# Graph layer on one core: tables of the one-hots moved from PSUM to SBUF, a ring of three pairs of banks for builds and gather sums

## The chip, the cores and the metric

The kernel runs on one core of one Trainium2 chip. The metric is the device time of one execution in microseconds (us); of the kernel before, the median of three runs is 2331.22 us (2329.91 to 2331.32).

## The reference

12500 nodes with 128 features, 400000 edges sorted by destination, two types of edges. Each edge carries its source's features through the linear layer of its type, the messages are summed by destination, the node's own linear layer is added, then relu, the residual and a layer norm:

```
Xs = X[src]
msg = where(edge_types == 0, Xs @ W_data.T + b_data, Xs @ W_control.T + b_control)
agg = segment_sum(msg, dst, num_segments=12500)
out = layernorm(x + relu(agg + (x @ W_self.T + b_self)), axis=-1)
```

## The kernel before

The sums are taken over x before the weights: for each node and each type, the sum of the sources' rows and the number of edges. Two paths do this side by side.

The dense path takes the nodes below 5632 in 88 blocks of 64. Of each block's edges, VectorE makes one-hots of sources (`hot_p`, `hot_q`, `make_onehots`, L1097) by comparing a table of numbers with the edges' keys, and TensorE multiplies them into counts of (source, node) (`build`, L620, in PSUM tensors `build_ps`, two pairs of banks, one for each half z of a batch). ACT copies the counts to SBUF as `cnt` (`evacuate`, L824), and TensorE multiplies `cnt` by all of x, held in SBUF as three 16-bit parts (`apply`, L638): 98 matmuls for a block, in eight steps. VectorE sums the three parts (`post`).

The gather path takes the edges from tile 1395 on in 173 pairs of groups. GpSimd gathers 10 times 128 rows of x by index, each by one indirect DMA (L551), into `rows`, 20 slots, which are two pairs. VectorE makes one-hots of the edge's place in a window of nodes (`hot`, `make_hot`, L1003), and TensorE sums the rows (`gather_sums`, L606, into `sum_ps`). ACT copies the sums to `sg` (`take_sums`, L816), TensorE turns them, VectorE adds them to `acc` (`add_sums`).

Everything is ordered by steps: each engine's program walks through the same list of steps s, and in each does what is due, in an order written out by hand. Step s of TensorE holds, in this order: the sums of a pair (every fourth step, with four such places left free), a build, a transpose or an output (`misc`), an eighth of a block's apply. VectorE makes the one-hots three steps ahead, and eight slots hold four batches. GpSimd gathers a pair once the pair two before it has been summed, and within a pair waits at three points for builds (`QUARTER`, L44 and L545), so that the gathers spread over the four steps. The prologue (lists of edges, splits of x, dense keys) runs beside the first steps.

The one-hot tables (`table_p`, `table_q`, and `HOT` for the gather path) lie in a PSUM bank of their own, `const_ps` (L284, L291 to L296, filled at L994 to L1000); `sum_ps` has another bank. A build waits for the copy two builds before (L626), the sums for the copy of the last sums (L610), the first build for all lists to be out of the banks (L628).

Of the kernel before, what the change touches and what calls it, by code (L numbers as in the profile page):

```python
# [8 lines left out]
F32 = mybir.dt.float32  # L9
# [7 lines left out]
P = 128  # L17
# [24 lines left out]
FIRST_X = 5  # L42
DKCH = 11
QUARTER = (0, 0, 0, 1, 1, 2, 2, 2, 3, 3)  # L44

# [3 lines left out]
def gnn_resnorm(nc, x, src, dst, etype, w_data, b_data, w_ctrl, b_ctrl, w_self, b_self, out):  # L49
# [95 lines left out]
    def dkeys_at(s):  # L145
        return s - 3 if 3 < s < DKCH + 3 else None

    job, jobs = {}, 2
    for s in range(STEPS):
# [16 lines left out]
    with ctx:  # L166
# [19 lines left out]
        hot_p = sb("hot_p", [P, 8, P, 2], BF16)  # L186
        hot_q = sb("hot_q", [P, 8, 2 * XBLOCKS, 2], BF16)
        src_t = sb("src_t", [P, GROUPS * GT], I32)
        key_t = sb("key_t", [P, GROUPS * GT])
# [61 lines left out]
        def region(b0, nb, dt):  # L251
# [31 lines left out]

        const_ps = psum("const_ps")  # L284
        build_ps = [psum(f"build{i}", 2 * WIDE) for i in range(2)]
        apply_ps = psum("apply_ps")
        sum_ps = psum("sum_ps")
        misc = psum("misc")
        end_ps = [build_ps[1][:, 0:D], build_ps[1][:, WIDE:WIDE + D], build_ps[0][:, WIDE:WIDE + D],
                  apply_ps[:, 0:D]]  # L290
        HOT = slice(0, 2 * WIN)  # L291
        TABLES = slice(2 * WIN, 2 * WIN + P + 2 * XBLOCKS)
        tables = const_ps[:, TABLES].bitcast(BF16).rearrange("p (w r) -> p w r", r=2)
        table_p, table_q = tables[:, 0:P, :], tables[:, P:P + 2 * XBLOCKS, :]
        twice = start_hot[:, :, :].rearrange("p k n -> p (k n)").bitcast(BF16)[:, 0:2 * (P + 2 * XBLOCKS)].rearrange(
            "p (w r) -> p w r", r=2)  # L296

# [10 lines left out]
        dve_step = sem("dve_step")  # L308
        act_step = sem("act_step")
        lists_ready = sem("lists_ready")  # L310
# [263 lines left out]
        def _(pe):  # L574
# [31 lines left out]
            def gather_sums(ps):  # L606

                pe.wait_ge(hot_ready, ps + 1)
                if ps:
                    pe.wait_ge(sg_ready, ps)  # L610
                for i in range(2 * GT):
                    g, j = i % 2, i // 2
                    slot = (2 * GT * ps + i) % SLOTS
                    pe.wait_ge(gathered[slot], 16 * (ps // AHEAD + 1))
                    part, st = slice(64 * g, 64 * g + 64), g * GT + j
                    last = pe.matmul(sum_ps[part, 0:D + 1], hot[:, ps % 3, st, :], rows[:, slot, 0:D + 1],  # L616
                                     start=(j == 0), stop=(j == GT - 1))
                last.then_inc(rows_used, 1)

            def build(n):  # L620

                pe.wait_ge(onehot_ready, n + 1)
                for z in range(2):
                    j = 2 * n + z
                    if j >= 2:
                        pe.wait_ge(evacuated, j - 1)  # L626
                    if n == 0:
                        pe.wait_ge(lists_stored, 2 * len(LISTS))  # L628
                    for i in range(2):
                        slot = (2 * n + z) % 8  # L630
                        for h in range(2):
                            half = slice(64 * h, 64 * h + 64)
                            o = WIDE * h + 2 * XBLOCKS * i
                            last = pe.matmul(build_ps[z][:, o:o + 2 * XBLOCKS], hot_p[half, slot, :, i],  # L634
                                             hot_q[half, slot, :, i], start=True, stop=True)
                    last.then_inc(built, 1)

            def apply(k, c):  # L638

                if c == 0:  # L640
                    pe.wait_ge(evacuated, 16 * (k + 1))
                    if k:
                        pe.wait_ge(posted, k)
                    if k == 0:
                        pe.wait_ge(wt_ready, 1)
                b0, b1 = XBLOCKS * c // 8, XBLOCKS * (c + 1) // 8
                if k == 0:
                    pe.wait_ge(x3_ready, -(-b1 // XB))
                for b in range(b0, b1):
                    last = pe.matmul(apply_ps[:, 0:385], cnt[:, k % 2, b, :], x3[:, b, 0:385],  # L650
                                     start=(b == 0), stop=(b == XBLOCKS - 1))
                if c == 7:
                    last.then_inc(applied, 1)
# [26 lines left out]
            def turn_ends():  # L680

                pe.wait_ge(end_loaded, 16 * TAIL)
                pe.wait_ge(evacuated, 2 * BATCHES)
                for j in range(TAIL):
                    r = ends[j].r
                    last = pe.transpose(build_ps[0][:, P * j:P * j + r], end_x[0:r, j, :], ident[0:r, 0:r])
                last.then_inc(end_turned, 1)
# [66 lines left out]
            with pe.If(general > 0):  # L754
                with pe.Fori(0, TILES) as t:
# [5 lines left out]
                    with pe.Fori(0, WINDOWS) as w:  # L761
                        pe.wait_ge(late_hot_ready, t * WINDOWS + w + 1)
                        pe.matmul(sum_ps[:, 0:LW], late_msg, late_hot, start=True, stop=True
                                  ).then_inc(late_summed, 1)
# [16 lines left out]
        def _(act):  # L781
# [34 lines left out]
            def take_sums(ps):  # L816

                act.wait_ge(rows_used, ps + 1)
                act.activation(sg[:, ps % 2, :], sum_ps[:, 0:D + 1], ACT.Copy).then_inc(act_step, 1)  # L819
                act.wait_ge(act_step, ps + 1)  # L820
                act.activation(zg[:, ps % 2, :], t_mask[:, 0, :], ACT.Copy,  # L821
                               scale=sg[:, ps % 2, D:D + 1]).then_inc(sg_ready, 1)

            def evacuate(n):  # L824
# [6 lines left out]
                for z in range(2):  # L831
                    act.wait_ge(built, 2 * n + z + 1)
                    c0 = 8 * (2 * (n % 8) + z)
                    o = cnt[:, k % 2, :, c0:c0 + 8].rearrange("p b (h m) -> p b h m", h=2)
                    i = build_ps[z][:, :].rearrange("p (h c) -> p h c", h=2)[:, :, 0:4 * XBLOCKS]
                    act.activation(o, i.rearrange("p h (m b) -> p b h m", b=XBLOCKS), ACT.Copy  # L836
# [103 lines left out]
        def _(dve):  # L940
# [52 lines left out]
            dve.wait_ge(iota_done, 5)  # L993
            dve.tensor_copy(const_ps[:, HOT], hot_i[:, :])  # L994
            twice_p, twice_q = twice[:, 0:P, :], twice[:, P:P + 2 * XBLOCKS, :]
            for r in range(2):
                dve.tensor_copy(twice_p[:, :, r], iota_q[:, 0:P])
                last = dve.tensor_single_scalar(twice_q[:, :, r], iota_q[:, :], 1.0, ALU.add)
            step(last)
            dve.tensor_copy(const_ps[:, TABLES], twice.rearrange("p w r -> p (w r)").bitcast(F32))  # L1000
            step(dve.tensor_copy(iota_n[:, :], iota_i[:, :]))

            def make_hot(ps):  # L1003
# [5 lines left out]
                elif 2 * ps % P == 0:  # L1009
                    dve.wait_ge(lists_stored, 2 * (2 * ps // P + 1))  # L1010
                keys = key_t[:, 2 * GT * ps:2 * GT * ps + 2 * GT]
                dve.tensor_tensor(hot[:, ps % 3, :, :],  # L1012
                                  const_ps[:, HOT].unsqueeze(1).to_broadcast([P, 2 * GT, 2 * WIN]),
                                  keys.unsqueeze(2).to_broadcast([P, 2 * GT, 2 * WIN]),
# [273 lines left out]
            with dve.If(general > 0):  # L1288
# [7 lines left out]
                with dve.Fori(0, TILES) as t:  # L1296
# [18 lines left out]
                    with dve.Fori(0, WINDOWS) as w:  # L1315
# [6 lines left out]
                        nodes_w = acc_all[:, bass.ds(w * LW, LW)]  # L1322
                        dve.tensor_tensor(nodes_w, sum_ps[:, 0:LW], nodes_w, ALU.add).then_inc(late_added, 1)
                        dve.wait_ge(late_added, t * WINDOWS + w + 1)
# [29 lines left out]
```

## Time and profile before

| | |
|---|---|
| time, median of 3 runs | 2331.22 us |
| profiled execution, its own time | 2331.19 us |
| its span, first to last instruction | 2329.3 us |
| TensorE busy (matmuls) | 2267.2 us, 97% |
| VectorE (DVE) busy | 1172.8 us, 50% |
| ScalarE (ACT) busy | 1301.0 us, 56% |
| GpSimd (POOL) busy | 1686.8 us, 72% |
| granted TensorE clock, mean | 0.997 |

Engines run at the same time, so their busy times don't add up to the span. TensorE's busy time is of pipelined matmuls. A gather on GpSimd is only the issuing of its DMA; the time between two of them that the profile puts down to nothing else is called issue. SP issues the plain DMAs. An idle engine matters only where another waits for it.

### The profile page before, as it was taken

What the parts mean: (1) busy time and instruction counts of PE and PEld (TensorE: products, weight loads), DVE (VectorE), ACT (ScalarE), POOL (GpSimd) and SP (SyncE); (2) the same over time, 40 slices, a digit from 0 to 9 for tenths busy, and PEclk for the clock granted to TensorE, in tenths of its full rate; (3) what the DMA queues carried; (4) which work ended last, traced back from release to release, by engine and by line L of the source; (5) the groups of instructions that cost most, each with busy time, mean ns of one, the idle gap of its engine ahead of it and who ended that gap; (6) DMA issues with size and microseconds to landing.
All of it is one profiled execution on the core that took longest, in us unless ns stands there. A gap on an engine that the chain in (4) does not pass through costs nothing.

```text
span 2329.3 us, 51022 instructions
## 1 busy us (share of the span) xinstructions
PE 2267.2 (97%) x19386; PEld 1381.3 (59%) x19386; DVE 1172.8 (50%) x3714; ACT 1301.0 (56%) x2319; POOL 1686.8 (72%) x1785
## 2 busy tenths in 40 slices
PE   3799999999999999999999999999999999999998
PEld 2466666666666666666666566566666666665665
DVE  8644544445454554455455445445545545454442
ACT  6555555555555555555555555555555555555553
POOL 6677776777777776777777777677777777677771
PEclk9999999999999999999999999999999999999999
DMA  8422221222222222222222222122222222222220
GB/s 216 112 58 60 59 64 52 61 61 61 60 60 64 58 64 53 58 61 59 62 61 63 60 62 60 50 62 60 61 61 62 60 62 60 58 56 59 61 61 22
DMA packets 111897, 149.30 MB, mean 64 GB/s; under 512 B 35060, under 2 KB 82227, under 8 KB 111649
## 3 DMA queue, kind: packets, MB, share of 16 engines
q0 software_dynamic: 57472, 117.82, 19.5%
q1 hardware_dynamic: 54177, 28.15, 4.4%
q8 instruction: 159, 2.61, 0.5%
q14 instruction: 89, 0.73, 0.1%
HBM read 137.03 MB, written 8.81 MB: 63 GB/s over the span
## 4 chain that ended last, share of the span: by engine, by line
PE 95%; DVE 2%; DMA 1%; issue 1%; SPq 1%; DVEq 0%; ACT 0%
PE apply_ps L650 61%; PE build L634 13%; PE sum_ps L616 9%; PE misc L659 2%; PE misc L700 2%; PE misc L678 1%; PE misc L703 1%; PE misc L701 1%; PE misc L702 1%; PE misc L665 1%; DMA key_dram<-fin 1%; PE misc L658 1%; PE misc L592 1%; PE misc L664 0%; DMA x<-in_edge_type 0%
## 5 line engine op out<-in xcount | busy, mean ns | idle before, releaser
L551 POOL DMA_INDIRECT rows<-in_x,src_t x1730 | 1642.8, 950 | 580.7 <-issue 498.8
L650 PE MATMUL apply_ps<-x,cnt 128*128 128x385 bf16 x8624 | 1543.2, 327 | 2.1 <-DVE sd L1174 2.1
L836 ACT ACTIVATE cnt<-build 128x784 bf16<-128x784 f32 x1408 | 1079.0, 818 | 550.1 <-PE build L634 550.0
L650 PEld LDWEIGHTS apply_ps<-x,cnt 128*128 128x128 bf16 x8624 | 847.7, 100 | 529.2 <-issue 34.7
L1152 DVE TENSOR_TENSOR acc_deg<-misc,acc_deg 2x32 f32 x346 | 61.9, 179 | 712.9 <-PE misc L659 584.3
L634 PE MATMUL build<-hot_q,hot_p 64*128 64x196 bf16 x5632 | 373.8, 250 | 19.9 <-ACT cnt L836 19.2
L1107 DVE TENSOR_TENSOR hot_q<-const_ps,key_pq 128x784 bf16<-128x784 bf16 x704 | 391.6, 556 | 0.0
L634 PEld LDWEIGHTS build<-hot_q,hot_p 64*128 64x128 bf16 x5632 | 206.0, 95 | 223.8 <-issue 205.8
L1107 DVE TENSOR_TENSOR hot_p<-const_ps,key_pq 128x512 bf16<-128x512 bf16 x704 | 292.0, 415 | 33.0 <-DVE acc L1154 20.7
L819 ACT ACTIVATE sg<-sum_ps 128x129 f32<-128x129 f32 x173 | 48.2, 279 | 421.4 <-PE sum_ps L616 410.7
L616 PE MATMUL sum_ps<-rows,hot 128*64 128x129 f32 x3460 | 232.8, 280 | 0.7 <-DMA rows<-in_x,src_t 0.7
L616 PEld LDWEIGHTS sum_ps<-rows,hot 128*64 128x64 f32 x3460 | 189.8, 137 | 56.4 <-issue 55.3
L1179 DVE SCALAR_TENSOR_TENSOR y_sb<-misc,x_u 128x128 f32<-128x128 f32 (+3 forms) x105 | 30.7, 292 | 258.8 <-PE misc L703 253.8
L1012 DVE TENSOR_TENSOR hot<-const_ps,key_t 128x640 f32<-128x640 f32 x173 | 141.1, 815 | 0.0
L1154 DVE TENSOR_TENSOR acc<-misc,acc 128x64 f32 x346 | 78.0, 225 | 0.6 <-issue 0.6
L659 PE MATMUL misc<-ident,sg 128*128 128x128 f32 x173 | 57.3, 331 | 0.0
L821 ACT ACTIVATE zg<-t_mask,sg 128x2 f16<-128x2 f32 x173 | 51.2, 296 | 5.7
L531 POOL DMA_INDIRECT key_raw<-key_dram,key_at x44 | 41.6, 946 | 15.2 <-issue 13.1
L869 ACT ACTIVATE out_sb<-y_sb,shift,rstd 128x128 f32<-128x128 f32 (+3 forms) x105 | 51.2, 487 | 0.4 <-DVE shift L1192 0.4
L700 PE MATMUL misc<-w_t,x_t 128*128 128x128 f32 (+3 forms) x210 | 49.9, 319 | 0.1
L1174 DVE TENSOR_REDUCE sd<-apply_ps 128x128 f32<-128x384 f32 x88 | 48.5, 551 | 0.0
L1173 DVE TENSOR_TENSOR zd<-t_mask,apply_ps 128x2 f16<-128x2 f32 x88 | 13.8, 157 | 55.6 <-PE apply_ps L650 55.6
(176 smaller groups left out, 951.6 us busy)
## 6 DMA issues: line engine op xcount, KB each, us to landing
rows<-in_x,src_t POOLq DMA_INDIRECT x1730
cnt<-in_x SPq DMA_DIRECT2D x13, 448.0 KB, 4.8
x_u<-in_x SPq DMA_DIRECT2D x43, 64.0 KB
out<-out_sb SPq DMA_DIRECT2D x43, 64.0 KB
key_dram<-fin SPq DMA_DIRECT2D x12, 196.5 KB, 2.4
x_u<-in_x SPq DMA_DIRECT2D x40, 53.5 KB
out<-out_sb SPq DMA_DIRECT2D x40, 53.5 KB
win_i<-in_dst SPq DMA_DIRECT2D x22, 64.0 KB
```

The source lines that it names most:

```text
L551: pool.indirect_dma_start(out=rows[:, slot, 0:D], out_offset=None, in_=x, in_offset=bass.IndirectOffsetOnAxis(ap=src_t[:, col:col + 1], ax ...
L616: last = pe.matmul(sum_ps[part, 0:D + 1], hot[:, ps % 3, st, :], rows[:, slot, 0:D + 1], start=(j == 0), stop=(j == GT - 1))
L634: last = pe.matmul(build_ps[z][:, o:o + 2 * XBLOCKS], hot_p[half, slot, :, i], hot_q[half, slot, :, i], start=True, stop=True)
L650: last = pe.matmul(apply_ps[:, 0:385], cnt[:, k % 2, b, :], x3[:, b, 0:385], start=(b == 0), stop=(b == XBLOCKS - 1))
L659: pe.transpose(misc[:, 0:P], sg[:, ps % 2, 0:D], ident[:, :]).then_inc(misc_full, 1)
L700: pe.matmul(o, x_t[:, i % 2, 0:v.r], w_t[:, 0, :], start=True, stop=False)
L821: act.activation(zg[:, ps % 2, :], t_mask[:, 0, :], ACT.Copy, scale=sg[:, ps % 2, D:D + 1]).then_inc(sg_ready, 1)
L836: act.activation(o, i.rearrange("p h (m b) -> p b h m", b=XBLOCKS), ACT.Copy).then_inc(evacuated, 1)
L1012: dve.tensor_tensor(hot[:, ps % 3, :, :], const_ps[:, HOT].unsqueeze(1).to_broadcast([P, 2 * GT, 2 * WIN]), keys.unsqueeze(2).to_broadcast ...
L1107: last = dve.tensor_tensor(to[:, z:z + 2, :, :], table.unsqueeze(1).to_broadcast([P, 2, w, 2]), keys.unsqueeze(2).to_broadcast([P, 2, w, 2 ...
L1152: dve.tensor_tensor(dw, misc[0:2, P + 32 * g:P + 32 * g + 32], dw, ALU.add)
L1154: dve.tensor_tensor(aw, misc[:, 64 * g:64 * g + 64].rearrange("p (t w) -> p t w", t=2), aw, ALU.add).then_inc(acc_step, 1)
```

## The change

The bank of the tables and the bank of the gather sums go. `build_ps` has three pairs of banks, not two. Builds and gather sums take turns in one ring of three: `sum_entry` and `build_entry` number them in TensorE's order, and entry e uses pair e mod 3 and waits until entry e - 3 has been copied out, by the one semaphore `evacuated`, which both ACT copies now raise. The three tables become SBUF tensors (`hot_t`, `tables`), and the copy into PSUM at L1000 goes. TensorE's wait for all lists moves from the first build to the first gather sum.

```diff
--- before.py
+++ after.py
@@ -41,6 +41,7 @@
 XB = 7
 FIRST_X = 5
 DKCH = 11
+BUFFERS = 3
 QUARTER = (0, 0, 0, 1, 1, 2, 2, 2, 3, 3)
 
 Unit = namedtuple("Unit", "n0 r turn out dense buf c0")
@@ -145,6 +146,16 @@
     def dkeys_at(s):
         return s - 3 if 3 < s < DKCH + 3 else None
 
+    sum_entry, build_entry = {}, {}
+    for s in range(STEPS):
+        if s in gather_at:
+            sum_entry[gather_at[s]] = len(sum_entry) + len(build_entry)
+        if batch_at(s) is not None:
+            for z in range(2):
+                build_entry[2 * batch_at(s) + z] = len(sum_entry) + len(build_entry)
+    ENTRIES = len(sum_entry) + len(build_entry)
+    assert max(gather_at) < TURN_END and len(sum_entry) == PAIRS and len(build_entry) == 2 * BATCHES
+
     job, jobs = {}, 2
     for s in range(STEPS):
         here = [k for k, f in (("keys", keys_at), ("ptr", ptr_at), ("sums", sums_at),
@@ -185,6 +196,8 @@
         hot = sb("hot", [P, 3, 2 * GT, 2 * WIN])
         hot_p = sb("hot_p", [P, 8, P, 2], BF16)
         hot_q = sb("hot_q", [P, 8, 2 * XBLOCKS, 2], BF16)
+        hot_t = sb("hot_t", [P, 2 * WIN])
+        tables = sb("tables", [P, P + 2 * XBLOCKS, 2], BF16)
         src_t = sb("src_t", [P, GROUPS * GT], I32)
         key_t = sb("key_t", [P, GROUPS * GT])
         off_i = sb("off_i", [1, GROUPS], I32)
@@ -281,19 +294,12 @@
         late_part = acc[:, 1, 0, 2 * D:3 * D]
         iota_late = acc[:, 1, 1, 0:LW].bitcast(I32)
 
-        const_ps = psum("const_ps")
-        build_ps = [psum(f"build{i}", 2 * WIDE) for i in range(2)]
+        build_ps = [psum(f"build{i}", 2 * WIDE) for i in range(BUFFERS)]
         apply_ps = psum("apply_ps")
-        sum_ps = psum("sum_ps")
         misc = psum("misc")
         end_ps = [build_ps[1][:, 0:D], build_ps[1][:, WIDE:WIDE + D], build_ps[0][:, WIDE:WIDE + D],
                   apply_ps[:, 0:D]]
-        HOT = slice(0, 2 * WIN)
-        TABLES = slice(2 * WIN, 2 * WIN + P + 2 * XBLOCKS)
-        tables = const_ps[:, TABLES].bitcast(BF16).rearrange("p (w r) -> p w r", r=2)
         table_p, table_q = tables[:, 0:P, :], tables[:, P:P + 2 * XBLOCKS, :]
-        twice = start_hot[:, :, :].rearrange("p k n -> p (k n)").bitcast(BF16)[:, 0:2 * (P + 2 * XBLOCKS)].rearrange(
-            "p (w r) -> p w r", r=2)
 
         lists_loaded = [sem(f"lists_loaded{i}") for i in range(len(LISTS))]
         bases_loaded = sem("bases_loaded")
@@ -306,7 +312,6 @@
         ident_zero = sem("ident_zero")
         ident_ready = sem("ident_ready")
         dve_step = sem("dve_step")
-        act_step = sem("act_step")
         lists_ready = sem("lists_ready")
         lists_turned = sem("lists_turned")
         lists_stored = sem("lists_stored")
@@ -606,14 +611,17 @@
             def gather_sums(ps):
 
                 pe.wait_ge(hot_ready, ps + 1)
-                if ps:
-                    pe.wait_ge(sg_ready, ps)
+                if ps == 0:
+                    pe.wait_ge(lists_stored, 2 * len(LISTS))
+                e = sum_entry[ps]
+                if e >= BUFFERS:
+                    pe.wait_ge(evacuated, e - BUFFERS + 1)
                 for i in range(2 * GT):
                     g, j = i % 2, i // 2
                     slot = (2 * GT * ps + i) % SLOTS
                     pe.wait_ge(gathered[slot], 16 * (ps // AHEAD + 1))
                     part, st = slice(64 * g, 64 * g + 64), g * GT + j
-                    last = pe.matmul(sum_ps[part, 0:D + 1], hot[:, ps % 3, st, :], rows[:, slot, 0:D + 1],
+                    last = pe.matmul(build_ps[e % BUFFERS][part, 0:D + 1], hot[:, ps % 3, st, :], rows[:, slot, 0:D + 1],
                                      start=(j == 0), stop=(j == GT - 1))
                 last.then_inc(rows_used, 1)
 
@@ -622,23 +630,22 @@
                 pe.wait_ge(onehot_ready, n + 1)
                 for z in range(2):
                     j = 2 * n + z
-                    if j >= 2:
-                        pe.wait_ge(evacuated, j - 1)
-                    if n == 0:
-                        pe.wait_ge(lists_stored, 2 * len(LISTS))
+                    e = build_entry[j]
+                    if e >= BUFFERS:
+                        pe.wait_ge(evacuated, e - BUFFERS + 1)
                     for i in range(2):
                         slot = (2 * n + z) % 8
                         for h in range(2):
                             half = slice(64 * h, 64 * h + 64)
                             o = WIDE * h + 2 * XBLOCKS * i
-                            last = pe.matmul(build_ps[z][:, o:o + 2 * XBLOCKS], hot_p[half, slot, :, i],
+                            last = pe.matmul(build_ps[e % BUFFERS][:, o:o + 2 * XBLOCKS], hot_p[half, slot, :, i],
                                              hot_q[half, slot, :, i], start=True, stop=True)
                     last.then_inc(built, 1)
 
             def apply(k, c):
 
                 if c == 0:
-                    pe.wait_ge(evacuated, 16 * (k + 1))
+                    pe.wait_ge(evacuated, build_entry[16 * k + 15] + 1)
                     if k:
                         pe.wait_ge(posted, k)
                     if k == 0:
@@ -680,7 +687,7 @@
             def turn_ends():
 
                 pe.wait_ge(end_loaded, 16 * TAIL)
-                pe.wait_ge(evacuated, 2 * BATCHES)
+                pe.wait_ge(evacuated, ENTRIES)
                 for j in range(TAIL):
                     r = ends[j].r
                     last = pe.transpose(build_ps[0][:, P * j:P * j + r], end_x[0:r, j, :], ident[0:r, 0:r])
@@ -760,7 +767,7 @@
                               start=True, stop=True).then_inc(late_both_ready, 1)
                     with pe.Fori(0, WINDOWS) as w:
                         pe.wait_ge(late_hot_ready, t * WINDOWS + w + 1)
-                        pe.matmul(sum_ps[:, 0:LW], late_msg, late_hot, start=True, stop=True
+                        pe.matmul(build_ps[0][:, 0:LW], late_msg, late_hot, start=True, stop=True
                                   ).then_inc(late_summed, 1)
                 pe.wait_ge(late_added, TILES * WINDOWS)
                 for u in range(LATE_UNITS):
@@ -816,8 +823,9 @@
             def take_sums(ps):
 
                 act.wait_ge(rows_used, ps + 1)
-                act.activation(sg[:, ps % 2, :], sum_ps[:, 0:D + 1], ACT.Copy).then_inc(act_step, 1)
-                act.wait_ge(act_step, ps + 1)
+                e = sum_entry[ps]
+                act.activation(sg[:, ps % 2, :], build_ps[e % BUFFERS][:, 0:D + 1], ACT.Copy).then_inc(evacuated, 1)
+                act.wait_ge(evacuated, e + 1)
                 act.activation(zg[:, ps % 2, :], t_mask[:, 0, :], ACT.Copy,
                                scale=sg[:, ps % 2, D:D + 1]).then_inc(sg_ready, 1)
 
@@ -832,7 +840,7 @@
                     act.wait_ge(built, 2 * n + z + 1)
                     c0 = 8 * (2 * (n % 8) + z)
                     o = cnt[:, k % 2, :, c0:c0 + 8].rearrange("p b (h m) -> p b h m", h=2)
-                    i = build_ps[z][:, :].rearrange("p (h c) -> p h c", h=2)[:, :, 0:4 * XBLOCKS]
+                    i = build_ps[build_entry[2 * n + z] % BUFFERS][:, :].rearrange("p (h c) -> p h c", h=2)[:, :, 0:4 * XBLOCKS]
                     act.activation(o, i.rearrange("p h (m b) -> p b h m", b=XBLOCKS), ACT.Copy
                                    ).then_inc(evacuated, 1)
 
@@ -991,13 +999,10 @@
 
             prepare_lists(0)
             dve.wait_ge(iota_done, 5)
-            dve.tensor_copy(const_ps[:, HOT], hot_i[:, :])
-            twice_p, twice_q = twice[:, 0:P, :], twice[:, P:P + 2 * XBLOCKS, :]
+            dve.tensor_copy(hot_t[:, :], hot_i[:, :])
             for r in range(2):
-                dve.tensor_copy(twice_p[:, :, r], iota_q[:, 0:P])
-                last = dve.tensor_single_scalar(twice_q[:, :, r], iota_q[:, :], 1.0, ALU.add)
-            step(last)
-            dve.tensor_copy(const_ps[:, TABLES], twice.rearrange("p w r -> p (w r)").bitcast(F32))
+                dve.tensor_copy(table_p[:, :, r], iota_q[:, 0:P])
+                dve.tensor_single_scalar(table_q[:, :, r], iota_q[:, :], 1.0, ALU.add)
             step(dve.tensor_copy(iota_n[:, :], iota_i[:, :]))
 
             def make_hot(ps):
@@ -1010,7 +1015,7 @@
                     dve.wait_ge(lists_stored, 2 * (2 * ps // P + 1))
                 keys = key_t[:, 2 * GT * ps:2 * GT * ps + 2 * GT]
                 dve.tensor_tensor(hot[:, ps % 3, :, :],
-                                  const_ps[:, HOT].unsqueeze(1).to_broadcast([P, 2 * GT, 2 * WIN]),
+                                  hot_t[:, :].unsqueeze(1).to_broadcast([P, 2 * GT, 2 * WIN]),
                                   keys.unsqueeze(2).to_broadcast([P, 2 * GT, 2 * WIN]),
                                   ALU.is_equal).then_inc(hot_ready, 1)
 
@@ -1320,7 +1325,7 @@
                                                  ).then_inc(late_step, 1)
                         dve.wait_ge(late_summed, t * WINDOWS + w + 1)
                         nodes_w = acc_all[:, bass.ds(w * LW, LW)]
-                        dve.tensor_tensor(nodes_w, sum_ps[:, 0:LW], nodes_w, ALU.add).then_inc(late_added, 1)
+                        dve.tensor_tensor(nodes_w, build_ps[0][:, 0:LW], nodes_w, ALU.add).then_inc(late_added, 1)
                         dve.wait_ge(late_added, t * WINDOWS + w + 1)
                         dve.wait_ge(late_step, t * COUNT + 6 + w)
                     dve.sem_inc(late_tile_done, 1)
```

## Rows read from the trace of the kernel before

**Rows 1.** Window 1200:1600: busy us (instructions) of PE PEld DVE ACT POOL; clock, DMA.
```profile
1200.00:1600.00 400.00, 399.99 (x3443) 244.00 (x3438) 195.93 (x627) 226.50 (x408) 294.32 (x313) 1.00 0.23 60
```

**Rows 2.** Waits of TensorE: line, waited for, total us, times, longest us.
```profile
PE build L634 <- ACT cnt L836: 19.2, 6, 4.6
PE misc L658 <- DVEq L1070: 5.0, 1, 5.0
```

**Rows 3.** GpSimd's gathers by line (busy, mean ns | idle), min/median/max ns, longest waits.
```profile
L551 POOL DMA_INDIRECT rows<-in_x,src_t x1730 | 1642.8, 950 | 580.7 <-issue 498.8 <-PE sum_ps L616 44.2 <-PE build L634 27.8
...
L551 POOL DMA_INDIRECT rows<-in_x,src_t x1730: 938/944/3276, 12.9 to 2282.4; - x193
...
POOL rows L551 <- PE sum_ps L616: 44.2, 18, 10.7
```

**Rows 4.** Prologue in order of time: start, us, engine, line [idle before, releaser].
```profile
31.78 0.38 ACT L790 ACTIVATE key_t<-build 128x90 f32<-128x90 f32 x1
...
62.63 6.17 ACT L836 ACTIVATE cnt<-build 128x784 bf16<-128x784 f32 x8
...
35.96 0.69 PE L616 MATMUL sum_ps<-rows,hot 128*64 128x129 f32 x2 [0.68 <-DMA rows<-in_x,src_t]
```

**Rows 5.** One-hots on VectorE by line: busy, mean ns | idle before.
```profile
L1107 DVE TENSOR_TENSOR hot_q<-const_ps,key_pq 128x784 bf16<-128x784 bf16 x704 | 391.6, 556 | 0.0
L1107 DVE TENSOR_TENSOR hot_p<-const_ps,key_pq 128x512 bf16<-128x512 bf16 x704 | 292.0, 415 | 33.0 <-DVE acc L1154 20.7
L1012 DVE TENSOR_TENSOR hot<-const_ps,key_t 128x640 f32<-128x640 f32 x173 | 141.1, 815 | 0.0
```

**Rows 6.** Gathers beside VectorE operations with two SBUF inputs, in order of time.
```profile
28.82 3.28 POOL L551 DMA_INDIRECT rows<-in_x,src_t  x1 [0.30 <-issue]
28.43 0.82 DVE L989 SCALAR_TENSOR_TENSOR x<-x 90x640 f32<-90x640 int32 x1
29.17 1.08 DVE L1118 TENSOR_TENSOR cnt<-cnt,x 128x896 f32<-128x896 f32 x1
...
45.37 0.94 POOL L551 DMA_INDIRECT rows<-in_x,src_t  x1 [0.30 <-issue]
45.36 1.13 DVE L1118 TENSOR_TENSOR cnt<-cnt,x 128x896 f32<-128x896 f32 x1
...
46.62 1.70 POOL L551 DMA_INDIRECT rows<-in_x,src_t  x1 [0.30 <-issue]
46.44 1.07 DVE L1134 TENSOR_TENSOR x<-cnt,x 128x896 bf16<-128x896 f32 x1
...
60.41 1.37 POOL L551 DMA_INDIRECT rows<-in_x,src_t  x1 [0.30 <-issue]
60.02 0.94 DVE L1118 TENSOR_TENSOR cnt<-cnt,x 128x768 f32<-128x768 f32 x1
60.88 0.28 DVE L1122 TENSOR_TENSOR cnt<-cnt,x 84x128 f32<-84x128 f32 x1
...
1044.46 0.32 DVE L1094 SCALAR_TENSOR_TENSOR key_n<-key_raw,key_ok 128x128 f32<-128x128 f32 x1
1044.52 1.05 POOL L551 DMA_INDIRECT rows<-in_x,src_t  x1 [0.30 <-issue]
```

**Rows 7.** A run of one-hots and a gather in it, in order of time.
```profile
1205.40 0.42 DVE L1107 TENSOR_TENSOR hot_p<-const_ps,key_pq 128x512 bf16<-128x512 bf16 x1 [0.16 <-DVE acc L1154]
1205.75 0.56 DVE L1107 TENSOR_TENSOR hot_q<-const_ps,key_pq 128x784 bf16<-128x784 bf16 x1
...
1208.89 0.56 DVE L1107 TENSOR_TENSOR hot_q<-const_ps,key_pq 128x784 bf16<-128x784 bf16 x1
...
1206.02 0.94 POOL L551 DMA_INDIRECT rows<-in_x,src_t  x1 [0.30 <-issue]
```

**Rows 8.** GpSimd at the first free place, TensorE's last gather sums.
```profile
357.83 0.94 POOL L551 DMA_INDIRECT rows<-in_x,src_t  x1 [8.10 <-PE sum_ps L616]
...
2295.09 1.32 PE L616 MATMUL sum_ps<-rows,hot 128*64 128x129 f32 x20
```

## The prediction

> **What bounds the kernel now.** I read the busy time by stretch first. From 1200 to 1600 us TensorE is busy 399.99 of 400 us at full clock [rows 1], and the stretches to either side of it read alike. In that long middle the time is TensorE's own work, and no shorter DVE or ACT operation can buy anything there. Next the list of what TensorE waits for: only two entries matter, 19.2 us before builds, in six waits for ACT's copies out of the two pairs of banks, and one wait of 5.0 us for VectorE, all in the prologue [rows 2]. The third view is GpSimd, which looks slack (busy for 294 of those 400 us [rows 1]) but isn't. It issues 1730 row gathers of 950 ns on average (median 944), and between them it loses 498.8 us to "issue", which is 0.3 us behind each one [rows 3]. So a gather costs 1.25 us, and 1730 of them take 2160 of the 2270 us between the first and the last. What GpSimd really waits for once it runs is 44.2 us (slots not yet read by TensorE) and 27.8 us (builds, by the pacing) [rows 3]: 72 us, 42 ns for each gather. GpSimd is the second engine in line, and by very little.
>
> **The ring of three pairs.** Work per step is unchanged: the same matmuls and the same ACT copies into other banks. In steady state TensorE waits for no evacuation now, so a third pair has nothing to remove there. After a gather sum the ring has the same depth as before (the build after next waits for the copy of the sums, which ACT does ahead of two builds), else one entry more. In the prologue it can lift the six waits. But ACT sets the rate there: it alternates splits of x with evacuations, and once the splits are through, eight copies run back to back from 62.63 us for 6.17 us [rows 4]; TensorE's saved time would run into the 5.0 us wait for VectorE that follows [rows 2]. I take 0; the bounds are 0 and -19.2 us. The wait for all three lists now stands ahead of the first gather sum instead of the first build; behind it would queue the sums and the builds of TensorE, and ACT's copy of the sums. ACT's last copy of a list ends at 32.16 us, and the sums go on waiting for rows until 35.96 us [rows 4]: 0.
>
> **The tables in SBUF: DVE's side.** Three kinds of VectorE operations change their source: 704 hot_p (415 ns), 704 hot_q (556 ns), 173 hot (815 ns) [rows 5]. They read a table in PSUM and keys in SBUF now, and will read both in SBUF. Duration: a two-input operation from SBUF takes 1.08 us for 896 elements and 0.94 for 768 [rows 6]; carried down by another 128 elements at that slope it is 0.80 for 640, against 815 ns with the table in PSUM [rows 5]. I take no change of duration. VectorE is half idle anyway. One copy to PSUM in the prologue goes; VectorE is ahead of nobody there: 0.
>
> **The tables in SBUF: GpSimd's side.** This is the term that counts. In rows 6 a gather starts at 46.62 us, 0.18 us after a VectorE operation with two SBUF inputs, which ends 0.89 us into it: the gather takes 1.70 us, 0.76 over the median, so it got going 0.13 us before the other's end. At 1044.52 us, 0.06 us after such an operation started, a gather is held too (1.05). At 45.37 us, 0.01 us after one, it isn't (0.94). At 60.41 us it takes 0.43 extra of 0.55 us overlap. So a gather is held when such an operation began at least 0.01 to 0.06 us ahead of it, until 0.12 to 0.15 us before that one's end. The contrast is a gather at 1206.02 us that starts in the middle of a hot_q with its table in PSUM: 0.94 us, not held [rows 7]. The tables in PSUM keep the 1581 one-hot operations off the gathers, and the change puts them on.
> Price: an operation of length L holds gathers that start in a window w of L - 0.17 us (bounds L - 0.21 and L - 0.13), for w/2 on average, so each adds w*w/2 times the rate of gathers, 1730/2270 = 0.762 per us. hot_p: w 0.245, 0.0300; hot_q: 0.386, 0.0745; hot: 0.645, 0.208. 704 x 0.1045 + 173 x 0.208 = 109.6; times 0.762 = 83.5 us, 48 ns for each gather, against 42 ns of slack. With the bounds of w: 67 and 101 us.
> What of this reaches the end: TensorE stalls only when GpSimd's backlog has eaten its lead. The last gather starts at 2282.4 us [rows 3] and ends near 2283.4, its sums start at 2295.1 [rows 8]: 11.7 us of lead. Data land up to 3.9 us after issue (pair 0's last gather ended at 32.1 [rows 6], its sums ran on at 35.96 [rows 4]), so 7.8 us can be eaten. Then there are four places without a gather; at each GpSimd now waits 8 to 10.7 us (the first is 8.10 [rows 8], the longest wait 10.7 [rows 3]), about 36 us together, which backlog will fill. The rest of the 72 us are small waits right behind these places, where GpSimd has just caught up; they come too early to be of use, and I count none (bounds: none and all 36). 83.5 - 36 - 7.8 = 39.7 us. Bounds: 67 less everything (80) is nothing; 101 less the lead alone is +93.
>
> **Two rules of the Trainium skill beside the rows.** "SBUF — State Buffer", section Who interferes with whom, says that a DVE instruction with two SBUF inputs contends with a GpSimd instruction that reads SBUF; the trace agrees (0.76 us at 46.62 [rows 6]). The same section says that a probe found tensor_tensor not to stall a DMA issued from GpSimd, since descriptor generation needs the write interface; by that the sum would be 0, and it is the third rival below; the trace disagrees with the same row. "VectorE: DVE Perf Modes", section The TRN2 errata, prices a DVE operation at 58 cycles plus its elements from SBUF and 120 from PSUM: an estimate by it is 0.065 us less for each of the 1581 operations, windows as much shorter, 58.5 us of holding and +15 instead of +40 (2346); the slope in rows 6 shows no such difference, so I don't use it.
>
> **The rivals.**
> First: GpSimd doesn't get in between two VectorE operations that follow each other without a gap. One-hots come in runs: from 1205.40 to 1209.45 us nine operations stand end to end [rows 7]. For my case speaks 60.41 us: the gather was let go at the end of the first operation though another of the same kind followed [rows 6]. Against it speaks 28.82 us: a gather that began beside one such operation (until 29.25) sat through the next one as well (until 30.25) and took 3.28 us [rows 6], though the transfers of the prologue may have had a part in that. If GpSimd loses always, a pair with one run of 4.05 us costs it 4.05 - 0.17 - 0.62 (half a period until a gather is due) = 3.3 us, 173 of them 564 us, 520 net; if only hot_p and hot_q merge (window 0.72 us), 704 x 0.26 x 0.762 + 27 = 166, 122 net. I put it at about +250: 2580.
> Second, the other side: faster. The third pair lifts the 19.2 us of waits for ACT, and the holding stays within the 80 us of waits and lead: 2312 at best. It needs TensorE's first apply steps to start earlier, so it fails if the 5.0 us wait grows by what was won, and it decides at 4.7 us of gain. Against it speaks that ACT is never idle over the last eight copies ahead of the first apply [rows 4].
> Third: the change doesn't matter. Either these operations (16-bit elements, two in a cycle, for which no row stands) don't hold gathers, or the holding is 67 us or less and the small waits are of use after all: 2331.
>
> **How the numbers follow.** The profiled execution took 2331.19 us (span 2329.3), within 0.03 us of the median 2331.22, so the sum goes on either: 2331.2 + 39.7 = 2371. Chances: this case 0.64, the runs 0.14, no change 0.15, faster 0.07. What a measurement of this kernel can tell from no change is 0.2%, 4.7 us. Faster 0.07; within 0.2% 0.15; slower 0.78. The likeliest case by itself reaches from 2336 to 2424. For 8 in 10 the range has to take in the unchanged time below, and above something of partly merged runs: 2329 to 2455. It leaves out the dear end of the runs (0.12) and most of the faster case (0.06).
>
> **What would show it.** The mean gather goes from 950 to about 998 ns, with some 400 or 500 of them held, each until a one-hot operation ends. GpSimd's waits for TensorE fall from 72 us to some 30. TensorE gets a new wait ahead of the gather sums, for rows from DMA, of about 40 us over the middle, mostly in the stretches before the four free places. The 19.2 us before builds shrink, with the first apply steps starting where they did. hot_p, hot_q and hot keep their durations within 0.02 us. I am wrong if gathers stay at 944 ns beside the one-hots (third rival), if they jump by whole runs (first), or if the waits for rows come from landing times and not from the issuing.

## The result and the profile after

The changed kernel takes 2405.65 us (median of 8 runs) against 2329.95 us of the kernel before (8 runs beside it): 75.7 us more, ratio 1.0327, 95% interval 1.0316 to 1.0339. It is slower.

GpSimd's gathers by line (busy us, mean ns of one | idle before, releasers): the gathers of rows, whose line before is the first of [rows 3], then those of the dense keys, after and before:

```profile
L556 POOL DMA_INDIRECT rows<-in_x,src_t x1730 | 1766.2, 1021 | 540.3 <-issue 498.3 <-PE build L641 28.2 <-ACT key_t L797 10.2
L536 POOL DMA_INDIRECT key_raw<-key_dram,key_at x44 | 45.9, 1044 | 13.4 <-issue 13.4
...
L531 POOL DMA_INDIRECT key_raw<-key_dram,key_at x44 | 41.6, 946 | 15.2 <-issue 13.1
```

Between the first gather and the last, GpSimd does the same 1730, and the mean has gone from 950 to 1021 ns. That is 123.4 us more (1766.2 less 1642.8), with the keys' 44 gathers 127.7 us (45.9 less 41.6 is 4.3). By the records, 467 of these 1774 gathers take over 0.96 us, where 29 did. Busy time of the engines from 1200 to 1600 us, columns as in [rows 1]:

```profile
1200.00:1600.00 400.00, 393.59 (x3327) 238.22 (x3325) 194.33 (x615) 218.10 (x390) 306.32 (x306) 1.00 0.22 58
```

TensorE is no longer always busy there. Next the page's groups for the one-hots, which answer to [rows 5], and for the gather sums on TensorE, after and (last line) before:

```profile
L1112 DVE TENSOR_TENSOR hot_q<-tables,key_pq 128x784 bf16<-128x784 bf16 x704 | 394.5, 560 | 0.0
L1112 DVE TENSOR_TENSOR hot_p<-tables,key_pq 128x512 bf16<-128x512 bf16 x704 | 295.4, 420 | 32.8 <-DVE acc L1159 20.4
L1017 DVE TENSOR_TENSOR hot<-hot_t,key_t 128x640 f32<-128x640 f32 x173 | 141.5, 818 | 0.0
L624 PE MATMUL build<-rows,hot 128*64 128x129 f32 x3460 | 262.8, 282 | 41.1 <-DMA rows<-in_x,src_t 40.0
...
L616 PE MATMUL sum_ps<-rows,hot 128*64 128x129 f32 x3460 | 232.8, 280 | 0.7 <-DMA rows<-in_x,src_t 0.7
```

The one-hots take 560, 420 and 818 ns, as before within 5 ns. The sums' matmuls take 282 ns each, but 40.0 us of idle time stands in front of them, for rows. Their busy time, the time in which at least one of them runs, rose from 232.8 to 262.8 us as well, though one takes 2 ns more: they overlap less. The likely reason is that single matmuls wait for single slots now. So a wait inside a group can hide in its busy time. TensorE's waits, which answer to [rows 2] (total us, times, longest us):

```profile
PE build L624 <- DMA rows<-in_x,src_t: 40.0, 59, 2.2
PE build L641 <- ACT cnt L844: 12.0, 7, 4.5
PE build L641 <- ACT sg L827: 7.4, 2, 3.8
PE misc L665 <- DVEq L1075: 5.4, 1, 5.4
```

The 19.2 us before builds have become 12.0 and 7.4 us, and the 5.0 us wait for VectorE has become 5.4: the ring has moved waits, not removed them. The chain of work that ended last, by engine, after and before:

```profile
PE 57%; POOL 28%; issue 9%; DMA 4%; DVE 2%; SPq 0%; ACT 0%; DVEq 0%
...
PE 95%; DVE 2%; DMA 1%; issue 1%; SPq 1%; DVEq 0%; ACT 0%
```

GpSimd and its issuing make up 37% of a chain that was TensorE's. How a gather is held, and for longer than one operation, in order of time:

```profile
187.24 0.41 DVE L1112 TENSOR_TENSOR hot_p<-tables,key_pq 128x512 bf16<-128x512 bf16 x1
187.58 0.55 DVE L1112 TENSOR_TENSOR hot_q<-tables,key_pq 128x784 bf16<-128x784 bf16 x1
187.64 2.12 POOL L556 DMA_INDIRECT rows<-in_x,src_t  x1 [0.30 <-issue]
188.05 0.41 DVE L1112 TENSOR_TENSOR hot_p<-tables,key_pq 128x512 bf16<-128x512 bf16 x1
188.39 0.55 DVE L1112 TENSOR_TENSOR hot_q<-tables,key_pq 128x784 bf16<-128x784 bf16 x1
190.07 0.95 POOL L556 DMA_INDIRECT rows<-in_x,src_t  x1 [0.30 <-issue]
```

The gather at 187.64 us starts 0.06 us after a `hot_q`. It isn't let go when that ends at 188.13, but goes on through the next hot_p and hot_q, until about the end of the run (operations that follow each other without a gap) at 188.94: 2.12 us in place of 0.94.

### The profile page after: what moved, and what is told of

Same layout as the page of the kernel before. It is cut to its first block, busy times and chain, and to the rows that moved or that the text cites. A ratio compares the mean times of both kernels' runs of the same rounds, so it can differ in the third digit from the quotient of the medians.

```text
span 2405.4 us, 51020 instructions
## 1 busy us (share of the span) xinstructions
PE 2302.5 (96%) x19386; PEld 1397.0 (58%) x19386; DVE 1182.6 (49%) x3713; ACT 1301.6 (54%) x2319; POOL 1814.5 (75%) x1785
## 4 chain that ended last, share of the span: by engine, by line
PE 57%; POOL 28%; issue 9%; DMA 4%; DVE 2%; SPq 0%; ACT 0%; DVEq 0%
PE apply_ps L657 36%; POOL rows L556 27%; PE build L641 8%; PE build L624 5%; DMA rows<-in_x,src_t 3%; PE misc L666 1%; PE misc L707 1%; POOL key_raw L536 1%; PE misc L685 1%; PE misc L708 1%; PE misc L710 1%; PE misc L709 1%; PE misc L672 1%; PE misc L665 1%; PE misc L597 1%
## 5 line engine op out<-in xcount | busy, mean ns | idle before, releaser
L556 POOL DMA_INDIRECT rows<-in_x,src_t x1730 | 1766.2, 1021 | 540.3 <-issue 498.3
L1112 DVE TENSOR_TENSOR hot_q<-tables,key_pq 128x784 bf16<-128x784 bf16 x704 | 394.5, 560 | 0.0
L827 ACT ACTIVATE sg<-build 128x129 f32<-128x129 f32 x173 | 48.3, 279 | 491.3 <-PE build L624 487.4
L1112 DVE TENSOR_TENSOR hot_p<-tables,key_pq 128x512 bf16<-128x512 bf16 x704 | 295.4, 420 | 32.8 <-DVE acc L1159 20.4
L624 PE MATMUL build<-rows,hot 128*64 128x129 f32 x3460 | 262.8, 282 | 41.1 <-DMA rows<-in_x,src_t 40.0
L624 PEld LDWEIGHTS build<-rows,hot 128*64 128x64 f32 x3460 | 201.7, 137 | 114.9 <-DMA rows<-in_x,src_t 58.4
L1017 DVE TENSOR_TENSOR hot<-hot_t,key_t 128x640 f32<-128x640 f32 x173 | 141.5, 818 | 0.0
L536 POOL DMA_INDIRECT key_raw<-key_dram,key_at x44 | 45.9, 1044 | 13.4 <-issue 13.4
```

Source lines behind the costliest of these rows:

```text
L536: pool.indirect_dma_start(out=key_raw[:, h, :], out_offset=None, in_=key_dram if g else key0_dram, in_offset=bass.IndirectOffsetOnAxis(ap= ...
L556: pool.indirect_dma_start(out=rows[:, slot, 0:D], out_offset=None, in_=x, in_offset=bass.IndirectOffsetOnAxis(ap=src_t[:, col:col + 1], ax ...
L624: last = pe.matmul(build_ps[e % BUFFERS][part, 0:D + 1], hot[:, ps % 3, st, :], rows[:, slot, 0:D + 1], start=(j == 0), stop=(j == GT - 1))
L1017: dve.tensor_tensor(hot[:, ps % 3, :, :], hot_t[:, :].unsqueeze(1).to_broadcast([P, 2 * GT, 2 * WIN]), keys.unsqueeze(2).to_broadcast([P, ...
L1112: last = dve.tensor_tensor(to[:, z:z + 2, :, :], table.unsqueeze(1).to_broadcast([P, 2, w, 2]), keys.unsqueeze(2).to_broadcast([P, 2, w, 2 ...
```

## The experiments

Theory H: a one-hot with both inputs in SBUF holds gathers back, GpSimd's issuing becomes the bound, and the ring of three gives and costs nothing. Rivals: R, the ring costs a part; L, the rows land late while GpSimd has time to spare; and no threshold, each us of holding costs its share. "Holding" is the time by which gathers take longer. Times are medians of several runs, and ratios are to runs of the kernel before beside them. A diff shows the lines that matter; "..." marks a cut.

**All three tables in SBUF, the banks as before.** The kernel before with

```diff
+        hot_t = sb("hot_t", [P, 2 * WIN])
+        tables = sb("tables", [P, P + 2 * XBLOCKS, 2], BF16)
...
-        tables = const_ps[:, TABLES].bitcast(BF16).rearrange("p (w r) -> p w r", r=2)
...
-                                  const_ps[:, HOT].unsqueeze(1).to_broadcast([P, 2 * GT, 2 * WIN]),
+                                  hot_t[:, :].unsqueeze(1).to_broadcast([P, 2 * GT, 2 * WIN]),
```

> The kernel before with all three one-hot tables in SBUF, and the banks as they were (two pairs for builds, one bank for gather sums). Theory H (one-hots with both inputs in SBUF hold the gathers back, GpSimd's issuing becomes the bound, the ring of three gives and costs nothing): the whole loss is here, 2395 to 2415 us, mean gather near 1021 ns against 950. Rival R (the shared ring of builds and sums costs a part, for instance through waits for the copies of the sums): clearly under that, 2370 or less.

2408.93 us against 2331.36: +77.6, ratio 1.0338 (1.0321 to 1.0356). Gathers by line, and TensorE's wait for rows:

```profile
L552 POOL DMA_INDIRECT rows<-in_x,src_t x1730 | 1763.6, 1019 | 539.5 <-issue 492.8 <-PE build L635 33.1 <-ACT key_t L791 10.4
L532 POOL DMA_INDIRECT key_raw<-key_dram,key_at x44 | 46.7, 1060 | 14.8 <-issue 13.1 <-DMA key_dram<-fin 1.7
...
PE sum_ps L617 <- DMA rows<-in_x,src_t: 35.0, 50, 2.1
```

The whole loss is there without the ring, with the same mean gather (1019 against 1021 ns). R falls.

**One table each.** The same edit for the table of hot alone, and for those of hot_p and hot_q alone.

> The kernel before with only the table of the gather path's one-hots (hot, 173 operations of 815 ns) in SBUF. H: 27 to 40 us of holding, mean gather 966 to 973 ns; that is less than the 48 us that waits and lead took up in the changed kernel, so the time stays, 2329 to 2336 us. A rival without a threshold (each us of holding costs its share of the end): 27/123 of 76, +17, 2348 us.

2334.63 us: +3.3, ratio 1.0015 (1.0006 to 1.0025).

```profile
L552 POOL DMA_INDIRECT rows<-in_x,src_t x1730 | 1681.0, 972 | 549.0 <-issue 494.9 <-PE build L635 34.1 <-ACT key_t L791 10.1
L532 POOL DMA_INDIRECT key_raw<-key_dram,key_at x44 | 42.0, 955 | 14.7 <-issue 13.1 <-DMA key_dram<-fin 1.6
```

> The kernel before with only the tables of the dense path's one-hots (hot_p and hot_q, 1408 operations) in SBUF. H: 56 to 83 us of holding, mean gather 982 to 998 ns; less the 48 us that are taken up: 2340 to 2366 us. With the run before it the two losses add up to less than the loss of both tables together, since the 48 us are taken off twice. Without a threshold: +50 to +60, 2381 to 2391 us.

2374.17 us: +42.8, ratio 1.0188 (1.0171 to 1.0205).

```profile
L551 POOL DMA_INDIRECT rows<-in_x,src_t x1730 | 1731.5, 1001 | 541.2 <-issue 502.0 <-PE build L634 25.3 <-ACT key_t L790 9.7
L531 POOL DMA_INDIRECT key_raw<-key_dram,key_at x44 | 44.6, 1013 | 15.1 <-issue 13.1 <-DMA key_dram<-fin 2.0
```

The first adds 38.6 us to GpSimd (1681.0 + 42.0 less the 1642.8 + 41.6 = 1684.4 of before) and costs 3.3; the second adds 91.7 and costs 42.8. Together the two would cost 46.1 us, and all tables at once cost 77.6: there is a threshold near 49 us, and each alone has it to itself, both together only once. It isn't sharp, since 38.6 us should have cost nothing. The second run missed what was expected by theory H: 2374.17 us against 2340 to 2366, with a mean gather of 1001 ns against 982 to 998. The threshold isn't what missed, since 91.7 us less the 48 us of the expectation are 43.7 and 42.8 were measured; there was more holding than expected.

**The same load without any holding.** The kernel before with one gather more at the end of 103 pairs:

```diff
...
+                if ps >= AHEAD and ps % 5 in (0, 2, 4):
+                    if extras[0]:
+                        pool.wait_ge(extra, 16 * extras[0])
+                    pool.indirect_dma_start(
+                        out=rows_x[:, :], out_offset=None, in_=x,
+                        in_offset=bass.IndirectOffsetOnAxis(ap=src_t[:, col:col + 1], axis=0),
+                    ).then_inc(extra, 16)
+                    extras[0] += 1
```

> The kernel before, tables in PSUM, with one more gather (its data used by nothing) at the end of 103 of the 173 pairs: 103 x 1.25 = 129 us more for GpSimd, about what the holding adds in the changed kernel, without any holding. H: 129 less the 48 that waits and lead take up, 2405 to 2415 us, mean gather still 950 ns. Rival L (the data land late when VectorE works in SBUF, GpSimd's issuing has slack): the time stays near 2331.

2409.57 us: +78.2, ratio 1.0339 (1.0321 to 1.0356).

```profile
L554 POOL DMA_INDIRECT rows<-in_x,src_t x1730 | 1641.0, 949 | 541.8 <-issue 496.5 <-PE build L645 33.8 <-ACT key_t L801 10.2
L563 POOL DMA_INDIRECT rows_x<-in_x,src_t x103 | 98.1, 952 | 31.4 <-issue 31.4
...
PE sum_ps L627 <- DMA rows<-in_x,src_t: 40.1, 58, 2.2
```

98.1 us of gathers and 31.4 us of issuing, 129.5 us, cost what 127.7 us of holding cost (78.2 us against 75.7), and the wait for rows is 40.1 us against 40.0. The gathers of rows take 949 ns each here. So it is GpSimd's time that counts, however it is spent, and L falls.

**Gathers left out.** Both kernels, with GpSimd's row gathers left out after the first two pairs:

```diff
-                for i in range(2 * GT):
+                for i in range(2 * GT if ps < AHEAD else 0):
...
-                    pe.wait_ge(gathered[slot], 16 * (ps // AHEAD + 1))
+                    pe.wait_ge(gathered[slot], 16)
```

> The kernel before with GpSimd's gathers left out after the first two pairs; TensorE sums the old rows, so the gather path's sums are wrong, all else runs. H: GpSimd issues 20 gathers, nothing waits for it, TensorE's own work is left: 2322 to 2331 us.

> The changed kernel with the same gathers left out (the gather path's sums are wrong). What is left of the change is the ring of three, and the tables in SBUF without anything to hold. H: the time of the run before within 3 us, 2320 to 2334 us. If the ring lifts the waits for ACT in the prologue: lower than that run by up to 19 us. If the shared ring costs (7.4 us of waits for the copy of the sums stand in the trace of after): higher by 5 us or more.

The kernel before: 2328.03 us (ratio to before 0.9993, 0.9983 to 1.0003). The changed kernel: 2328.10 us (0.9995, 0.9985 to 1.0004). TensorE's waits, first without the change, then with it:

```profile
PE build L634 <- ACT cnt L836: 19.9, 6, 4.9
PE misc L658 <- DVEq L1070: 4.2, 1, 4.2
```

```profile
PE build L641 <- ACT cnt L844: 11.9, 7, 4.5
PE build L641 <- ACT sg L827: 7.3, 2, 3.8
PE misc L665 <- DVEq L1075: 4.9, 1, 4.9
```

The ring by itself is worth nothing that can be measured: 19.9 us of waits became 11.9 and 7.3, and a wait for VectorE follows in both. And 2328 us is the time with nearly all of the row gathers gone: the kernel before lies within 2 us of it (2329.1 us beside these runs), so that there is nothing for a faster gather to win.

**Nine gathers of ten.** The changed kernel, the tenth gather of each pair left out from the third pair on; the sums don't wait for its slot again:

```diff
-                for i in range(2 * GT):
+                for i in range(2 * GT if ps < AHEAD else 2 * GT - 1):
...
-                    pe.wait_ge(gathered[slot], 16 * (ps // AHEAD + 1))
+                    pe.wait_ge(gathered[slot], 16 * (ps // AHEAD + 1) if i < 2 * GT - 1 else 16)
```

> The changed kernel with the tenth gather of every pair left out from the third pair on (old rows stand in its slot, so the gather path's sums are wrong): 171 gathers less, about 171 x 1.32 = 226 us of GpSimd's time. The one-hots still hold the nine others. H (the holding matters only because GpSimd has no time to spare): 2326 to 2334 us, with the mean gather still at 1010 to 1030 ns and waits for rows of under 2 us. If the rows came late for another reason (each held gather delays the sums it belongs to): the waits for rows stay near 40 us and the time near 2400.

2333.36 us, ratio 1.0016 (1.0006 to 1.0026). Gathers, TensorE's sums, and GpSimd's waits for slots:

```profile
L556 POOL DMA_INDIRECT rows<-in_x,src_t x1559 | 1609.6, 1032 | 609.2 <-issue 441.3 <-PE build L624 131.8 <-PE build L641 26.3
L624 PE MATMUL build<-rows,hot 128*64 128x129 f32 x3460 | 232.3, 280 | 0.5 <-issue 0.5
...
POOL rows L556 <- PE build L624: 131.8, 78, 13.6
```

The gathers are held as much as ever (1032 ns), the sums have no wait for rows left and are back at 232.3 us, and 73 of the 76 us are back (2333.36 less 2330.63 of before is 2.7). Holding harms next to nothing while GpSimd has time: it waits 131.8 us for slots here.

**A memset between the one-hots.** The changed kernel with a column written ahead of every one-hot operation (hot too):

```diff
...
+                    dve.memset(gap_t[:, 2 * n + k:2 * n + k + 1], 0.0)
                     last = dve.tensor_tensor(
```

> The changed kernel with a memset of one column ahead of every hot_p, hot_q and hot, so that no two of them follow each other directly. In the trace of after some 25 held gathers sit through one or more whole operations beyond the first, about 24 of the 123 us. If lost runs are a part of the loss: mean gather near 1007 ns, 2380 to 2390 us. If the gaps change nothing (GpSimd loses or wins by phase, a memset between is no help): 1021 ns, 2400 to 2410 us.

2371.41 us against 2329.1: +42.3, ratio 1.0178 (1.0161 to 1.0195).

```profile
L557 POOL DMA_INDIRECT rows<-in_x,src_t x1730 | 1729.6, 1000 | 539.6 <-issue 497.4 <-PE build L642 29.3 <-ACT key_t L798 10.3
L537 POOL DMA_INDIRECT key_raw<-key_dram,key_at x44 | 43.6, 992 | 15.2 <-issue 13.1 <-DMA key_dram<-fin 2.1
```

A held gather, in order of time:

```profile
490.42 0.82 DVE L1019 TENSOR_TENSOR hot<-hot_t,key_t 128x640 f32<-128x640 f32 x1
490.44 0.06 DVE L1018 MEMSET gap_t<- 128x1 f32 x1
490.46 1.59 POOL L557 DMA_INDIRECT rows<-in_x,src_t  x1 [0.30 <-issue]
491.16 0.42 DVE L1115 TENSOR_TENSOR hot_p<-tables,key_pq 128x512 bf16<-128x512 bf16 x1
491.19 0.06 DVE L1114 MEMSET gap_t<- 128x1 f32 x1
```

The gather at 490.46 us starts 0.04 us after a `hot`, which ends at 491.24. It ends at 492.05, so it was let go at about 491.11, 0.13 us before the hot was through, and the next hot_p, at 491.16, didn't hold it. In the changed kernel 29 row gathers took over 1.64 us, 20 of them after the prologue (65 us); here 8 do and in the kernel before 7, all in the prologue.

The memsets took 36.6 us off the gathers (1766.2 less 1729.6) and 33 us off the time (75.7 less 42.3). Not all of that is runs: by the records of the changed kernel 28 gathers sat through one or more operations beyond the first, and lost about 25 us there, near the 24 of the expectation; the other 11 us or so are holding by single operations. Nor is it shown that a memset by itself frees a gather. In the prologue the gather of [rows 6] at 28.82 us sits through an operation that has a memset ahead of it in the program (L1133, recorded just after the start of L1134), in the kernel before. In the run with memsets between the one-hots, a gather beside the same operations (second fence) takes 2.97 us:

```profile
30.20 1.07 DVE L1134 TENSOR_TENSOR x<-cnt,x 128x896 bf16<-128x896 f32 x1
30.21 0.07 DVE L1133 MEMSET x<- 128x14 bf16 x1
```

```profile
28.54 2.97 POOL L557 DMA_INDIRECT rows<-in_x,src_t  x1 [0.30 <-issue]
```

And the memsets moved the gathers against the one-hots. In the changed kernel 18 of the 28 that waited for more than one operation started at one of three offsets: 275 to 300 ns before the end of a hot_p, 350 to 366 before that of a hot, 480 to 496 before that of a hot_q. There 53 gathers started with the next one-hot close behind; with memsets 14 did, and none of them waited for a second operation.

**No pacing.** The changed kernel without the waits for builds within a pair:

```diff
-                    if ps >= AHEAD and i and QUARTER[i] != QUARTER[i - 1]:
+                    if False:
```

> The changed kernel without GpSimd's three waits for builds within a pair; it still waits for the slots of the pair two before. In the trace of after 28.2 us of these waits are left, though GpSimd is the bound. If they are time lost to the bound: 2372 to 2382 us. If they fall where GpSimd would have to wait anyway, as the prediction took the small waits: 2400 to 2410 us.

2405.17 us, ratio 1.0319 (1.0301 to 1.0336): nothing gained. GpSimd's waits in the changed kernel (total us, times, longest us):

```profile
POOL rows L556 <- issue: 498.3, 1635, 0.3
POOL rows L556 <- PE build L641: 28.2, 88, 1.5
```

and the gathers and the issuing without the pacing:

```profile
L556 POOL DMA_INDIRECT rows<-in_x,src_t x1730 | 1765.0, 1020 | 537.8 <-issue 526.1 <-ACT key_t L797 10.1 <-PE build L624 1.7
...
POOL rows L556 <- issue: 526.1, 1726, 0.3
```

The 88 waits were 0.32 us each on average, and with them gone issuing has grown by 27.8 us over 91 gathers. So they were nearly all the ordinary issue time of 0.305 us, which the profile put down to TensorE's semaphore.

## Why the prediction was right in kind and short in size

It gave +40 us, in a range of -2 to +124; measured is +75.7. The path was right, one term of the sum was too small.

**GpSimd as the second engine in line, and the threshold: right.** The experiments give what is eaten without cost: added GpSimd time less added time of the kernel is 52.0 us (the change), 48.3 (all tables), 48.9 (dense tables), 46.5 (memsets), and 49.5 or so (extra gathers: 1641.0 + 41.6 + 129.5 less 1684.4, less 78.2). The step for what the backlog may eat gave 36 + 7.8 = 43.8 us.

**The slack of 72 us: wrong, without harm.** It took the waits for TensorE [rows 3] whole. Of 580.7 us of idle, 1729 issues of 0.305 us are 527 and the first wait for the lists 9.9 (0.3 of it an issue); 44 us are left, 25 ns for each gather and not 42. The "small waits" that I counted as too early to be of use were nearly all issue time, as the run without pacing shows for the changed kernel. The 36 us of the four free places were most of what there was. I had taken the right value for a wrong reason, and the low bound, which gave back the small waits, rested on time that didn't exist.

**The holding, 83.5 us: mis-sized, and this is the step that failed.** Measured: 123.4 us. Two things were missing. The first is the first rival's mechanism, which I had as an alternative and which comes on top: in a run of operations without a gap, most held gathers are let go at the end of the first, as at 60.41 us in [rows 6], and some only one or more operations later, as at 28.82. I had given it 0.14 as an all-or-nothing case at +122 or more; it holds for 28 gathers, and about 25 of the 40 us that were missing are theirs. I had read the row at 28.82 us wrongly. It doesn't end with the operation that ends at 30.25: the next one with two SBUF inputs (L1134) runs from 30.20 to 31.27, and the gather ends at 32.10, so it was let go at about 31.16, 0.11 us before that one's end. Three operations account for the whole 3.28 us, and the transfers of the prologue aren't needed. It should have been priced as a share.

The second is the price of a single operation, which was too low by some 15 us. With memsets between, the gathers take 86.8 us more (1729.6 less 1642.8), close to 83.5, but the run with the table of hot alone, where no such operation follows another, holds 38.2 us (1681.0 less 1642.8), and its share of the sum was 173 x 0.208 x 0.762 = 27.4. The sum takes gathers to start evenly over the time; whether they do was not measured. That the memset run came out at 2371.41 us where I had said 2371 is partly luck: it added 42.3 us and not 39.7, to a base 2.1 us lower.

**VectorE's durations: right** (560, 420 and 818 ns against 556, 415 and 815). By an estimate from the 58 and 120 cycles of the Trainium skill, "VectorE: DVE Perf Modes", section The TRN2 errata, they would be 65 ns shorter from SBUF; no operation here is shorter. The Trainium skill's rule on two SBUF inputs ("SBUF — State Buffer", section Who interferes with whom) was borne out (mean gather 950 to 1021 ns); the finding in the same section that a probe's tensor_tensor didn't stall a DMA was not, for these indirect gathers.

**The ring at 0: right.** Shown by the pair without gathers (2328.03 and 2328.10 us), and by the same loss without the ring. The faster rival falls with it. The third rival, that 16-bit one-hots hold nothing, falls with the dense tables alone (mean gather 1001 ns).

**What was to be seen.** The mean gather was to be 998 ns (1021); 400 to 500 gathers held (467); a new wait for rows of about 40 us (40.0). That last number agreed by chance: 40.0 us stand as idle time, and 30 more went into the busy time of the sums, which spread out. As forecast, the waits lie ahead of the free places: by the records there is none from 400 to 500, from 1000 to 1100, from 1500 to 1700 and from 2100 to 2200 us, behind each of the four. TensorE's first apply step starts at 71.67 us, against 71.38 before.

What stays open is why a gather waits for more than one operation. Most of these come at a few narrow offsets of its start against the end of the first operation; no run here tells what decides it, nor how much of what the memsets gave is the pause and how much the shift of the starts. Keys in PSUM and tables in SBUF, which would show that it is the pair of SBUF inputs and not the tables, wasn't tried.

## What to carry to other kernels

Before moving an operand between PSUM and SBUF, look at what other engines do meanwhile: here a bank spent on constant tables kept VectorE's one-hots from holding GpSimd's gathers, and was worth 3%. An engine at 72% busy was the next bound, since each of its gathers brings 0.305 us of issuing that busy time doesn't count: take slack from period times count, and not from the list of waits. Added load was almost free up to the slack and cost in full beyond it, so two parts that cost 3 and 43 us by themselves cost 78 together.

## What the runs showed of the hardware

A gather that starts during a VectorE operation with two inputs in SBUF is held until about 0.13 us before that operation's end (1.59 us at 490.46, in place of 0.94). In a run of such operations it may wait for several of them (2.12 us at 187.64). With a memset of one column (59 ns) ahead of each one-hot, no gather after the prologue waited for more than one, row gathers over 1.64 us fell from 29 to 8, and 33 us came back for 1581 more instructions; whether by the pause or by the shift is open. Other VectorE operations with two SBUF inputs held gathers in the kernel before too, in the prologue.
